# A graph network's first node stage: its own projection with the weights stationary, turned back by TensorE

## The chip, the cores and the metric

One core of one Trainium2 chip runs the whole program. The metric is the device time of one execution in microseconds. Besides the plain runs there is one profiled execution, from which all rows come: one hardware profile of every instruction on the engines, with the granted clock of TensorE and the DMA traffic.

## The reference

Four layers of a graph network on 12500 nodes of 128 features and 200000 edges, each followed by a residual addition and a layer normalization. The change touches the end of the first layer only:

```python
def _L0_gnn_ref(h, weight, bias, src, dst, rel):
    hw = jnp.einsum('ni,rio->rno', h, weight)      # 8 relations and the node's own
    msg = hw[rel, src] + bias[rel]
    agg = jax.ops.segment_max(msg, dst, num_segments=n)
    ...
    out = hw[-1] + agg + bias[-1]                  # own projection and its bias
    return jax.nn.relu(out)
x = _layernorm(x + _L0_gnn_ref(x, L0_gnn_weight, L0_gnn_bias, src, dst, edge_type_8), axis=-1)
```

The second layer begins with `h = x @ W.T + b` for every node, and this table is made in the same stage of the kernel.

## The kernel before

The program is a row of phases with a barrier between each two: a front phase, then by turns an edge pass (gathers per edge, segment operations) and a node phase. In the front phase ScalarE issues a list of small loads (weights, biases, indices; function `load` of its block, L249 and following) ahead of its first copy, and TensorE makes the table of the first layer; the nodes' features, turned so that features lie on partitions, are put to DRAM as `x_cols`.

The change lies in `node_phase` with `kind == "max"`, the stage `n1`. Nodes are taken 512 at a time (`B`), as four tiles of 128 (`T`); with padding that makes 25 steps. Most buffers are rings of four (`R`). Each engine runs its own list of functions in program order, written out flat by `run_flat`: in iteration m, an entry (f, o) does f for step m + o. Engines wait for each other by semaphores that count steps; `done(s, b)` is the count at which step s - b is through.

A step goes through these functions:

- SyncE `load`: the turned features `n_xin` (L1115) and the rows `n_x` (L1119), after the variance of four steps earlier; GpSimd `gather`: four indirect DMAs of aggregated rows (L1148), after the same.
- TensorE `own_rows` (L1187): for each tile the features are the stationary operand and the own weights the moving one, and a second matmul with one row of ones adds the bias into the same PSUM bank (L1193, L1194).
- VectorE `begin`: own rows plus scaled aggregated rows, in place in PSUM (L1275), relu and residual (L1278), statistics (L1241, L1245), variance (L1247).
- ScalarE `root` (L1384), VectorE `end` (L1254, L1255), ScalarE `norm_x` (L1393, four pieces of 128 columns with scale and bias from columns).
- TensorE `turn`: four transposes of the normalized rows (L1174); ScalarE `flip`: the copy out of PSUM (L1418); TensorE `multiply`: four products with the next layer's weights (L1183); VectorE `make`: bias and copy to the table (L1356, two pieces of 256 columns).
- SyncE `store`: the normalized rows (L1123) and the table's rows (L1129).

The orders are: TensorE `own_rows` of step m+1, `turn` and `multiply` of m-1; ScalarE `norm_x` and `flip` of m-1, `root` of m; VectorE `end` of m-1, `make` of m-2, `begin` of m; SyncE `load` of m+3, `store` of m-2. An FP32 matmul shows as two records in the trace, a transpose as one.

PSUM holds in this stage two banks of own rows, two of transposes and four of products, all eight.

Of the kernel before, what the change touches and what calls it, by code (L numbers as in the profile page):

```python
# [27 lines left out]
P = 128  # L28
# [23 lines left out]
def done(s, back=0):  # L52


    return s.n + (CREDIT + 1 - back)
# [72 lines left out]
def front_phase(K, table0, x_cols):  # L128
# [11 lines left out]
    K.upper = sb(c, "upper", [P, P])  # L140
    K.w0 = sb(c, "w0", [P, (RELS0 + 1) * P])
    K.b0 = sb(c, "b0", [P, (RELS0 + 1) * P])
    K.w1t = sb(c, "w1t", [P, P])
    K.b1 = sb(c, "b1", [P, P])
    K.w2 = sb(c, "w2", [P, 2 * P])
# [23 lines left out]
    with ExitStack() as t:  # L169
# [40 lines left out]
        in_rows, in_marks, stored = K.sem(t, "i_in_rows"), K.sem(t, "i_in_marks"), K.sem(t, "i_stored")  # L210
        i_made, iotas, i_chain = K.sem(t, "i_made"), K.sem(t, "i_iotas"), K.sem(t, "i_chain")
        block = K.phase(t)
        LOADS = 16

        def in_slot(k):

# [28 lines left out]
        @block.scalar  # L245
        def _(act):
            half = RELS0 // 2

            def load(dst_, src_):  # L249
                act.dma_start(dst_, src_).then_inc(loaded, 16)  # L250

            act.dma_start(K.w0[:, half * P:].rearrange("i (r o) -> i r o", o=P),
                          io["w0"][half:].rearrange("r i o -> i r o")).then_inc(w_loaded, 16)
            act.dma_start(ids[:, :], io["rule_ids"].rearrange("(k a) -> k a", a=1)).then_inc(ids_in, 16)
            load(w1[:, :], io["w1"])
            load(K.b1[:, :], io["b1"].partition_broadcast(P))
            load(K.w2[:, 0:P], io["w2"])
            load(al[:, :], io["attn_l"].rearrange("h (f a) -> (h f) a", a=1))
            load(ar[:, :], io["attn_r"].rearrange("h (f a) -> (h f) a", a=1))
            load(K.b2[:, :], io["b2"].partition_broadcast(P))  # L260
            load(K.wr[:, :].rearrange("i (r o) -> i r o", o=P), io["wr"].rearrange("r i o -> i r o"))
            load(K.wkq[:, 0:P], io["wk"][0:P, :])
            load(K.wkq[:, P:2 * P], io["wq"])
            load(wk2[:, :], io["wk"][P:2 * P, :])
            load(wk3[:, :], io["wk"][2 * P:3 * P, :])
            load(K.bq[:, :], io["bq"].partition_broadcast(P))
            load(bk[:, :], io["bk"].rearrange("(f a) -> f a", a=1))
            load(K.b3[:, :], io["b3"].partition_broadcast(P))
            load(K.gamma[:, :], io["gamma"].partition_broadcast(P))
            load(K.beta[:, :], io["beta"].partition_broadcast(P))  # L270
            for a, b in ((src, io["src_t"]), (rel8, io["rel8_t"]), (rel32, io["rel32_t"]), (dst, io["dst_t"])):
                act.dma_start(a[:, :], b).then_inc(in_rows, 16)
            for a, b in ((cur, io["dst"][1:EP + 1]), (prev, io["dst"][0:EP]), (flat32, io["rel32"])):
                act.dma_start(a[:, :], b.rearrange("(p j) -> p j", p=P)).then_inc(in_marks, 16)

            def flip(s):
                act.wait_ge(flat, s.n + 1)
                if s.n >= R:
                    act.wait_ge(product, T * (s.n - R + 1))
                    act.wait_ge(s_xt[s.k], 16 * s.turn)  # L280
                act.activation(xt[s.k][:, :], pt[s.n % 2][:, :], ACT.Copy).then_inc(flipped, 1)

            def put_tables(s):
                if s.n == 10:
                    act.wait_ge(i_made, 1)
                    act.dma_start(K.idx0, rel8[:, :]).then_inc(stored, 16)
                    act.dma_start(K.idx3, rel32[:, :]).then_inc(stored, 16)
                if s.n == 17:
                    act.wait_ge(i_made, 2)
                    for a, b in ((keep, K.keep), (cap, K.cap), (relb, K.rel)):  # L290
                        act.dma_start(b.rearrange("(p j) -> p j", p=P), a[:, :]).then_inc(stored, 16)

            run_flat(N, R, [(flip, 0), (put_tables, 0)])
            act.wait_ge(stored, 16 * 5)
# [732 lines left out]
def node_phase(K, name, kind, rows_in, x_in=None, x_out=None, self_in=None, table=None,  # L1027
# [18 lines left out]
    with ExitStack() as t:  # L1046
# [6 lines left out]
        xin = ring("xin", (P, B)) if kind == "max" else None  # L1053
        rows = ring("rows", (P, T, width))
        own = [K.bank(t, f"{name}_own{k}") for k in range(2)] if kind in ("max", "sum") else None
        steps = {"max": "y", "sum": "y", "gat": "vwy", "lse": "uvw", "mix": "uvwzy"}[kind]
        u, v, w_, y, z = (ring(n) if n in steps else None for n in "uvwyz")
        recip = ring("recip", (P, T, HEADS)) if kind == "gat" else None
# [10 lines left out]
        projected, wided = S("projected"), S("wided")  # L1069
        h = ring("h", (P, T, cols)) if makes else None  # L1070
        pt = [K.bank(t, f"{name}_pt{k}") for k in range(2)]
        pm = [K.bank(t, f"{name}_pm{k}") for k in range(4)] if makes else None
        s_ld = [S(f"ld{k}") for k in range(R)]
        s_rows = [S(f"rows{k}") for k in range(R)]
        s_sc = [S(f"sc{k}") for k in range(R)]
# [16 lines left out]
        free = S("free")  # L1092
        block = K.phase(t)
        owned = S("owned")
        owned_used = S("owned_used")

        def rows_of(ap, s):
# [11 lines left out]
        def _(sp):  # L1109
            def load(s):  # L1110

                hold(sp, free, varied[NORMS - 1] if NORMS else projected, done(s, R) if NORMS else halves(s, R))
                if kind == "max":
                    hold(sp, free, owned, done(s, R))
                    sp.dma_start(xin[s.k][:, :], self_in[:, s.n * B:(s.n + 1) * B]).then_inc(s_ld[s.k], 16)  # L1115
                if kind == "lse":
                    sp.dma_start(xt[s.k][:, :], xt_in[:, s.n * B:(s.n + 1) * B]).then_inc(s_ld[s.k], 16)
                else:
                    sp.dma_start(x[s.k][:, :, :], rows_of(x_in, s)).then_inc(s_ld[s.k], 16)  # L1119
# [49 lines left out]
        def _(pe):  # L1169
# [7 lines left out]
            def multiply(s):  # L1177
                pe.wait_ge(flipped, done(s))
                w = {"max": K.w1t, "sum": K.w2, "gat": K.wkq}[kind]
                pe.wait_ge(made, done(s, 2))  # L1180
                for j in range(T):
                    bank, at = pm[2 * (s.k % 2) + j // 2], (j % 2) * cols
                    ins = pe.matmul(bank[:, at:at + cols], xt[s.k][:, j * P:(j + 1) * P], w[:, 0:cols],  # L1183
                                    start=True, stop=True)
                ins.then_inc(product, 1)

            def own_rows(s):  # L1187
                pe.wait_ge(s_ld[s.k], 16 * n_ld * (s.turn + 1))
                pe.wait_ge(owned_used, done(s, 2))
                at = slice(RELS0 * P, (RELS0 + 1) * P)  # L1190
                for j in range(T):
                    q = slice(j * P, (j + 1) * P)
                    pe.matmul(own[s.k % 2][:, q], xin[s.k][:, q], K.w0[:, at], start=True, stop=False)  # L1193
                    ins = pe.matmul(own[s.k % 2][:, q], K.ones[0:1, :], K.b0[0:1, at], start=False, stop=True)  # L1194
                ins.then_inc(owned, 1)

            def project(s):
# [15 lines left out]
                pe.sem_inc(product, CREDIT)  # L1213
            if kind == "max":
                pe.sem_inc(owned, CREDIT)
                run_flat(N, R, [(own_rows, 1), (turn, -1), (multiply, -1)])
            elif kind == "gat":
                run_flat(N, R, [(turn, -1), (multiply, -1), (project, -2)])
            elif kind == "lse":
                run_flat(N, R, [(project, 0)])  # L1220
            elif makes:
                run_flat(N, R, [(turn, -1), (multiply, -1)])

        @block.vector
        def _(dve):
# [121 lines left out]
            def make(s):  # L1347
                if scatters:
                    dve.wait_ge(s_sc[s.k], 16 * T * s.turn)
                dve.wait_ge(s_st[s.k], 16 * n_st * s.turn)  # L1350
                dve.wait_ge(product, done(s))
                for q in range(2):
                    bank = pm[2 * (s.k % 2) + q][:, 0:2 * cols].rearrange("p (t c) -> p t c", t=2)
                    here = h[s.k][:, 2 * q:2 * q + 2, :]
                    if kind == "max":
                        ins = dve.tensor_tensor(here, bank, K.b1[:, :].unsqueeze(1).to_broadcast([P, 2, P]), ALU.add)  # L1356
                    elif kind == "sum":
                        ins = dve.tensor_copy(here, bank)
                    else:
                        dve.tensor_copy(here[:, :, 0:P], bank[:, :, 0:P])  # L1360
                        ins = dve.tensor_tensor(here[:, :, P:2 * P], bank[:, :, P:2 * P],
                                                K.bq[:, :].unsqueeze(1).to_broadcast([P, 2, P]), ALU.add)
                ins.then_inc(made, 1)
# [17 lines left out]
        def _(act):  # L1381
# [25 lines left out]
            def log(s):  # L1407
                act.wait_ge(s_rows[s.k], 16 * T * (s.turn + 1))
                act.wait_ge(fresh, done(s, R))
                act.activation(w_[s.k][:, :, :], rows[s.k][:, :, P:2 * P], ACT.Ln).then_inc(logged, 1)  # L1410

            def flip(s):
                act.wait_ge(turned, done(s))
                act.wait_ge(product, done(s, R))
# [29 lines left out]
                run_flat(N, R, [(log, 0), (widen, -1)])  # L1444
            elif kind == "gat":
                run_flat(N, R, [(flip, -1), (root, 0), (widen, -2)])
            elif makes:
                run_flat(N, R, [(norm_x, -1), (flip, -1), (root, 0)])
            else:
# [73 lines left out]
```

## Time and profile before

| what | value |
|---|---|
| median of 3 runs | 12725.56 us (12724.08 to 12725.62) |
| profiled execution, its own time | 12719.74 us |
| its span, first to last instruction | 12717.7 us |
| mean granted TensorE clock of the span | 0.758 |
| TensorE busy, whole span | 7704.8 us (61%) |
| VectorE busy, whole span | 8638.0 us (68%) |
| GpSimd busy, whole span | 8841.9 us (70%) |
| ScalarE busy, whole span | 4821.3 us (38%) |
| stage n1, first load to last store issued | 2211.3 to 2452.5 us |

The shares over the whole span are means over eleven phases with different limits, so a single stage has to be read from its own windows. In the rows, PE is TensorE's matmuls, PEld its weight loads, DVE VectorE, ACT ScalarE, POOL GpSimd and SPq, ACTq the DMA issues of SyncE and ScalarE. A clock of 0.50 is 1.2 GHz, 1.00 is 2.4 GHz. An arrow names what ended the idle time of an engine before a row.

### The profile page before, as it was taken

The numbers are of one execution on the slowest core, as the hardware profiler recorded it, in microseconds if no ns is written. First come the engines' busy times: TensorE is split into PE (matmuls) and PEld (weight loads), VectorE is DVE, ScalarE is ACT, GpSimd is POOL, SyncE is SP. The second block draws the span as 40 slices with busy tenths as digits, with TensorE's granted clock in tenths as the row PEclk, the third lists the DMA queues.
The fourth block names the chain that finished last, engine by engine and source line by source line (L and its number), as shares of the span: only waits on it lengthen the run. The fifth ranks groups of instructions, "written<-read, shape, count | busy, mean of one in ns | idle before, by whom it ended". The sixth has DMA issues, their size and how long they took to land. (4 is left out here: it accounts for less than half of the span.)

```text
span 12717.7 us, 176940 instructions
## 1 busy us (share of the span) xinstructions
PE 7704.8 (61%) x32797; PEld 4922.6 (39%) x32797; DVE 8638.0 (68%) x12201; ACT 4821.3 (38%) x9291; POOL 8841.9 (70%) x8654
## 2 busy tenths in 40 slices
PE   7444444733333346666666677888888876666662
PEld 3333333533333334444444433444444424444441
DVE  5545544322222259999999968999999917777767
ACT  0111111211111125555555546666666643333334
POOL 2777777477777778888888865555555567777775
PEclk8555555555555568888888899999999988888886
DMA  8555555466666645555555588888888878989885
GB/s 278 131 132 132 131 132 129 141 185 184 184 185 184 176 124 138 139 138 139 138 139 138 138 282 263 282 281 281 282 281 282 276 278 249 256 254 257 252 249 153
DMA packets 3078227, 2542.02 MB, mean 200 GB/s; under 512 B 556964, under 2 KB 2682664, under 8 KB 3078120
## 3 DMA queue, kind: packets, MB, share of 16 engines
q1 hardware_dynamic: 1617840, 1025.35, 28.8%
q10 hardware_dynamic: 1182168, 941.99, 22.4%
q0 software_dynamic: 278112, 573.54, 18.5%
q8 instruction: 33, 0.54, 0.0%
q14 instruction: 74, 0.61, 0.0%
HBM read 1370.76 MB, written 1168.89 MB: 200 GB/s over the span
## 5 line engine op out<-in xcount | busy, mean ns | idle before, releaser
L670 POOL DMA_INDIRECT e_g<-table,e_ix x6272 | 6576.4, 1049 | 2762.0 <-issue 1804.3
L690 PE MATMUL e_pg<-ident,e_g 128*128 128x128 f32 x7840 | 1714.9, 358 | 3074.4 <-DMA e_g<-table,e_ix 2297.6
L690 PEld LDWEIGHTS e_pg<-ident,e_g 128*128 128x128 f32 x7840 | 1144.0, 180 | 3579.2 <-issue 1839.4
L993 ACT ACTIVATE e_out<-e_po 128x512 f32<-128x512 f32 x1960 | 1160.1, 592 | 3605.7 <-PE e_po L730 3504.9
L670 POOL DMA_INDIRECT e_g<-table_rel,e_ix x1568 | 1479.6, 944 | 560.0 <-issue 450.6
L730 PE MATMUL e_po<-ident,e_o 128*128 128x128 f32 x7840 | 1611.6, 344 | 18.5 <-ACT e_out L996 8.4
L878 DVE TENSOR_TENSOR_SCAN e_o<-e_keepr,e_o,e_pg 128x512 f32<-128x512 bf16 x392 | 501.8, 1280 | 1465.0 <-PE e_pg L690 1465.0
L730 PEld LDWEIGHTS e_po<-ident,e_o 128*128 128x128 f32 x7840 | 1283.8, 184 | 533.0 <-issue 491.8
L878 DVE TENSOR_TENSOR_SCAN e_o<-e_capr,e_o,e_pg 128x512 f32<-128x512 bf16 x392 | 501.7, 1280 | 982.4 <-PE e_pg L690 943.4
L701 PE MATMUL e_pf<-ident,e_first 128*128 128x128 f32 x4704 | 843.6, 309 | 427.5 <-DVE e_spread L781 377.0
L711 PE MATMUL e_ps<-e_gs,left 128*128 128x512 f32 x784 | 513.0, 741 | 900.2 <-DVE e_spread L781 897.8
L781 DVE TENSOR_TENSOR_SCAN e_spread<-e_capr,e_spread,e_pf 128x512 f32<-128x512 bf16 x784 | 991.4, 1265 | 29.1 <-issue 14.6
L701 PEld LDWEIGHTS e_pf<-ident,e_first 128*128 128x128 f32 x4704 | 647.8, 161 | 803.6 <-DVE e_spread L781 477.5
L781 DVE TENSOR_TENSOR_SCAN e_pf<-e_capr,e_pf 128x512 f32<-128x512 bf16 x392 | 506.3, 1292 | 613.4 <-PE e_pf L701 599.2
L983 ACT ACTIVATE e_a<-e_d 128x512 f32<-128x512 f32 x392 | 246.9, 630 | 1410.3 <-DVE e_d L884 1404.2
L724 PE MATMUL e_ps<-e_a,quarter 128*128 128x512 f32 x784 | 553.3, 798 | 24.6 <-ACT e_at L988 23.3
L956 ACT ACTIVATE e_grow<-e_d 128x512 f32<-128x512 f32 x784 | 489.2, 624 | 183.8 <-DVE e_d L830 181.8
L847 DVE TENSOR_TENSOR_SCAN e_ss<-e_grow,e_ss,e_ps 128x512 f32<-128x512 f32 x392 | 501.7, 1280 | 77.5 <-ACT e_ps L965 68.1
L804 DVE TENSOR_TENSOR_SCAN e_mprev<-e_sc,e_mprev,e_capr 128x512 f32<-128x512 f32 x392 | 503.4, 1284 | 30.4 <-DVE e_sc L796 20.0
L818 DVE TENSOR_TENSOR_SCAN e_mprev<-e_ps,e_mprev,e_capr 128x511 f32<-128x511 f32 x392 | 502.1, 1281 | 14.0
L712 PE MATMUL e_ps<-e_spread,ident 128*128 128x512 f32 x784 | 511.6, 742 | 0.0
L940 ACT ACTIVATE e_t<-e_ps 128x512 f32<-128x512 f32 x392 | 234.3, 598 | 727.8 <-PE e_ps L712 727.5
(191 smaller groups left out, 14217.2 us busy)
## 6 DMA issues: line engine op xcount, KB each, us to landing
rows<-e_out ACTq DMA_DIRECT2D x1176, 256.0 KB
e_first<-first_rows SPq DMA_DIRECT2D x1176, 256.0 KB
e_capr<-cap SPq DMA_DIRECT2D x1568, 128.0 KB
rows_rel<-e_out ACTq DMA_DIRECT2D x392, 512.0 KB
rows_gat<-e_out ACTq DMA_DIRECT2D x392, 264.0 KB
table_rel<-n_wide ACTq DMA_DIRECT2D x200, 512.0 KB
e_g<-table,e_ix POOLq DMA_INDIRECT x6272
e_keepr<-keep SPq DMA_DIRECT2D x784, 128.0 KB, 3.8
```

The lines of the kernel that those rows point to most:

```text
L670: pool.indirect_dma_start(g[s.k][:, j, :], None, table, bass.IndirectOffsetOnAxis(ix[s.k][:, j:j + 1], 0)).then_inc(s_g[s.k], 16)
L690: ins = pe.transpose(bank[:, j * P:(j + 1) * P], g[s.k][:, j, :], K.ident[:, :])
L701: ins = pe.transpose(pf[s.k % NF][:, j * P:(j + 1) * P], first[s.k][:, j, :], K.ident[:, :])
L711: pe.matmul(bank[:, :], K.left[:, :], gs[s.k][:, :], start=True, stop=False)
L712: pe.matmul(bank[:, :], K.ident[:, :], spread[s.k][:, :], start=False, stop=True).then_inc(scored, 1)
L724: pe.matmul(bank[:, :], K.quarter[:, :], a[s.k][:, :], start=True, stop=True).then_inc(scored, 1)
L730: ins = pe.transpose(po[0][:, j * P:(j + 1) * P], o[s.k][:, j * P:(j + 1) * P], K.ident[:, :])
L781: dve.tensor_tensor_scan(out[:, :], cap[s.k][:, :], pf[s.k % NF][:, :], carry[:, B - 1:B], ALU.min, ALU.max).then_inc(filled, 1)
L804: dve.tensor_tensor_scan(mprev[s.k][:, :], sc[:, B * s.k:B * (s.k + 1)], cap[s.k][:, :], mprev[s.prev][:, B - 1:B], ALU.max, ALU.min).then ...
L818: dve.tensor_tensor_scan(mprev[s.k][:, 1:B], ps[s.k % NS][:, 0:B - 1], cap[s.k][:, 1:B], mprev[s.k][:, 0:1], ALU.max, ALU.min).then_inc(ma ...
L878: dve.tensor_tensor_scan(o[s.k][:, :], mark[s.k][:, :], pg[s.k % NG][:, :], o[s.prev][:, B - 1:B], op0, op1).then_inc(scanned, 1)
L993: ins = act.activation(out[s.k][:, :, 0:P], po[0][:, :].rearrange("p (t f) -> p t f", f=P), ACT.Copy)
```

## The change

For `kind == "max"` alone, `own_rows` is split in three. `own_product` (TensorE, two steps ahead) takes the own weights as the stationary operand and 512 columns of the turned features as the moving one; the result lies in one new PSUM bank with features on partitions. `flip_own` (ScalarE) copies it to SBUF and adds the bias, which is now one value per partition, a column `K.b0own` loaded in the front phase. `own_rows` (TensorE, one step ahead) turns it back with four transposes into the two banks that VectorE reads as before. The products of `multiply` take one bank a step, not two (two banks in all, not four), and `make` reads them in one instruction of 512 columns. SyncE's loads wait for `own_made`, not for `owned`.

```diff
@@ front_phase
+    K.b0own = sb(c, "b0own", [P, 1])
...
-        LOADS = 16
+        LOADS = 17
...
             load(K.b1[:, :], io["b1"].partition_broadcast(P))
+            load(K.b0own[:, :], io["b0"][RELS0:RELS0 + 1, :].rearrange("r f -> f r"))
@@ node_phase
+        ownt = K.bank(t, f"{name}_ownt") if kind == "max" else None
+        own_sb = ring("own_sb", (P, B)) if kind == "max" else None
...
-        pm = [K.bank(t, f"{name}_pm{k}") for k in range(4)] if makes else None
+        pm = [K.bank(t, f"{name}_pm{k}") for k in range(2 if kind == "max" else 4)] if makes else None
...
-                    hold(sp, free, owned, done(s, R))
+                    hold(sp, free, own_made, done(s, R))
...
-                    bank, at = pm[2 * (s.k % 2) + j // 2], (j % 2) * cols
+                    if kind == "max":
+                        bank, at = pm[s.k % 2], j * cols
+                    else:
+                        bank, at = pm[2 * (s.k % 2) + j // 2], (j % 2) * cols
...
+            def own_product(s):
+                pe.wait_ge(s_ld[s.k], 16 * n_ld * (s.turn + 1))
+                pe.wait_ge(own_flipped, done(s, 1))
+                pe.matmul(ownt[:, :], K.w0[:, RELS0 * P:(RELS0 + 1) * P], xin[s.k][:, :],
+                          start=True, stop=True).then_inc(own_made, 1)
+
             def own_rows(s):
-                pe.wait_ge(s_ld[s.k], 16 * n_ld * (s.turn + 1))
+                pe.wait_ge(own_flipped, done(s))
                 pe.wait_ge(owned_used, done(s, 2))
-                at = slice(RELS0 * P, (RELS0 + 1) * P)
                 for j in range(T):
                     q = slice(j * P, (j + 1) * P)
-                    pe.matmul(own[s.k % 2][:, q], xin[s.k][:, q], K.w0[:, at], start=True, stop=False)
-                    ins = pe.matmul(own[s.k % 2][:, q], K.ones[0:1, :], K.b0[0:1, at], start=False, stop=True)
+                    ins = pe.transpose(own[s.k % 2][:, q], own_sb[s.k][:, q], K.ident[:, :])
                 ins.then_inc(owned, 1)
...
-                run_flat(N, R, [(own_rows, 1), (turn, -1), (multiply, -1)])
+                pe.sem_inc(own_made, CREDIT)
+                run_flat(N, R, [(own_product, 2), (turn, -1), (own_rows, 1), (multiply, -1)])
...
+                if kind == "max":
+                    dve.tensor_tensor(h[s.k][:, :, :], pm[s.k % 2][:, :].rearrange("p (t c) -> p t c", t=T),
+                                      K.b1[:, :].unsqueeze(1).to_broadcast([P, T, P]), ALU.add).then_inc(made, 1)
+                    return
...
+            def flip_own(s):
+                act.wait_ge(own_made, done(s))
+                act.wait_ge(owned, done(s, R))
+                act.activation(own_sb[s.k][:, :], ownt[:, :], ACT.Identity,
+                               bias=K.b0own[:, 0:1]).then_inc(own_flipped, 1)
...
+            elif kind == "max":
+                act.sem_inc(own_flipped, CREDIT)
+                run_flat(N, R, [(norm_x, -1), (flip_own, 2), (flip, -1), (root, 0)])
```

## Rows read from the trace of the kernel before

**Rows 1.** Windows, first node stage: stretch, length, engines' busy us (count), clock, DMA.

```profile
2240.00:2280.00 40.00, 37.25 (x122) 27.43 (x121) 17.62 (x77) 9.36 (x24) 17.51 (x19) 0.50 0.49 139
```

**Rows 2.** Timeline of one step: start, us, engine, line, operation, count, idle before.

```profile
2308.61 2.07 PE L1183 MATMUL n_pm<-w1t,n_xt 128*128 128x128 f32 x8 [0.69 <-ACT n_xt L1418]
...
2310.47 0.64 PE L1193 MATMUL n_own<-w,n_xin 128*128 128x128 f32 x2
2310.79 0.76 DVE L1356 TENSOR_TENSOR n_h<-n_pm,b 128x256 f32<-128x256 f32 x2 [1.74 <-PE n_pm L1183]
...
2314.89 0.17 DVE L1247 TENSOR_SCALAR n_var<-n_mv 128x4 f32<-128x4 f32 x1
...
2315.61 0.43 SPq L1119 DMA_DIRECT2D n_x<-in_x  x1
...
2316.10 1.11 PE L1174 MATMUL n_pt<-ident,n_xn 128*128 128x128 f32 x4
...
2317.25 0.60 ACT L1418 ACTIVATE n_xt<-n_pt 128x512 f32<-128x512 f32 x1 [6.43 <-PE n_pt L1174]
...
2317.90 2.07 PE L1183 MATMUL n_pm<-w1t,n_xt 128*128 128x128 f32 x8 [0.69 <-ACT n_xt L1418]
```

**Rows 3.** Timeline, VectorE's first addition of the first and of the last step.

```profile
2221.64 1.13 DVE L1275 SCALAR_TENSOR_TENSOR n_own<-n_rows,ninv,n_own 128x128 f32<-128x128 f32 x4 [11.89 <-DMA n_rows<-rows,nidx]
...
2441.57 1.12 DVE L1275 SCALAR_TENSOR_TENSOR n_own<-n_rows,ninv,n_own 128x128 f32<-128x128 f32 x4
```

**Rows 4.** Groups by line of the stage: count, busy us, mean ns, idle before, releaser.

```profile
L1194 PEld LDWEIGHTS n_own<-b,ones 1*128 1x128 f32 x200 | 49.7, 306 | 22.5 <-issue 22.5
```

**Rows 5.** Timeline of the front stage: loads ahead of 512-column records, transposes.

```profile
27.72 0.34 PEld L334 LDWEIGHTS n_pm<-w,n_xt 128*128 128x128 f32 x1 [0.52 <-issue]
28.58 0.34 PEld L334 LDWEIGHTS n_pm<-w,n_xt 128*128 128x128 f32 x1 [0.52 <-issue]
...
32.61 0.19 PEld L334 LDWEIGHTS n_pm<-w,n_xt 128*128 128x128 f32 x1 [0.24 <-issue]
33.04 0.19 PEld L334 LDWEIGHTS n_pm<-w,n_xt 128*128 128x128 f32 x1 [0.24 <-issue]
...
35.61 0.60 PE L325 MATMUL n_pt<-ident,n_x 128*128 128x128 f32 x4
```

**Rows 6.** Timeline of the stage's last step.

```profile
2445.00 0.17 DVE L1247 TENSOR_SCALAR n_var<-n_mv 128x4 f32<-128x4 f32 x1
...
2445.65 0.16 DVE L1255 SCALAR_TENSOR_TENSOR n_shift<-n_mv,n_rdev 128x4 f32<-128x4 f32 x1
...
2445.93 1.65 ACT L1393 ACTIVATE n_xn<-n_y,n_shift,n_rdev 128x128 f32<-128x128 f32 x4 [0.52 <-DVE n_shift L1255]
...
2447.63 1.12 PE L1174 MATMUL n_pt<-ident,n_xn 128*128 128x128 f32 x4 [2.78 <-ACT n_xn L1393]
...
2449.43 2.07 PE L1183 MATMUL n_pm<-w1t,n_xt 128*128 128x128 f32 x8 [0.69 <-ACT n_xt L1418]
...
2451.62 0.76 DVE L1356 TENSOR_TENSOR n_h<-n_pm,b 128x256 f32<-128x256 f32 x2 [5.13 <-PE n_pm L1183]
```

**Rows 7.** Timeline, first and last of one step's four gathers.

```profile
2306.04 0.94 POOL L1148 DMA_INDIRECT n_rows<-rows,nidx  x1 [4.62 <-DVE n_var L1247]
...
2309.77 0.94 POOL L1148 DMA_INDIRECT n_rows<-rows,nidx  x1 [0.30 <-issue]
```

**Rows 8.** Windows of the front stage and of the second node stage.

```profile
80.00:100.00 20.00, 19.18 (x50) 8.31 (x49) 16.35 (x23) 1.37 (x3) 0.00 (x0) 1.00 0.98 353
...
4460.00:4480.00 20.00, 13.84 (x43) 10.09 (x44) 12.94 (x51) 7.56 (x19) 15.43 (x16) 0.72 0.58 167
```

**Rows 9.** Line 1119's loads in the first node stage.

```profile
DMA to landing us min/median/max: 3.4/3.5/7.1
```

**Rows 10.** Line 1119's loads in the third node stage.

```profile
DMA to landing us min/median/max: 3.4/5.2/6.7
```

**Rows 11.** Timeline of the front stage, one small load of a column.

```profile
3.64 0.58 ACTq L250 DMA_DIRECT2D al<-in_attn_l  x1
```

More of the change, by code:

```diff
@@ L1094, in node_phase @@
         owned = S("owned")
+        own_made, own_flipped = S("own_made"), S("own_flipped")
         owned_used = S("owned_used")
@@ L1354, in make @@
                     here = h[s.k][:, 2 * q:2 * q + 2, :]
-                    if kind == "max":
-                        ins = dve.tensor_tensor(here, bank, K.b1[:, :].unsqueeze(1).to_broadcast([P, 2, P]), ALU.add)
-                    elif kind == "sum":
+                    if kind == "sum":
                         ins = dve.tensor_copy(here, bank)
```

## The prediction, written before the change was run

> **What bounds the kernel now.** I read the windows of the stage first, then the timeline of one step, the two ends of the stage and its groups by line. The change touches one stage of the whole run: the first node stage, 25 steps of 512 nodes. In its windows TensorE is busy for more than 37 of 40 us while VectorE has 17.6 and ScalarE 9.4, and the granted clock is 0.50, the 1.2 GHz level [rows 1]. The timeline confirms that TensorE has the stage: every step repeats one pattern without a gap but one. The own projection runs from 2310.47 to 2316.10, 5.63 us; the four transposes start there, and the products start at 2317.90, 1.80 us later, because they wait for ScalarE's copy of the transposes; the eight product records take the 1.86 us from 2308.61 to 2310.47 [rows 2]. 5.63 + 1.80 + 1.86 = 9.29 us a step. VectorE's first addition of own rows starts at 2221.64 in the first step and at 2441.57 in the last one [rows 3]: 219.93 us over 24 intervals, 9.16 on average. What lies ahead of the first (loads and gathers landing) and behind the last (one step's chain) is not TensorE's repeated load, so I count 24 intervals and not 25 steps.
>
> **What the change removes.** All 16 records of the own projection, 5.63 us a step, with the switching between a 128-row and a 1-row matmul: before the pieces of the bias the weight loads stood idle 22.5 us over 100 pairs, 0.23 each [rows 4].
>
> **What it adds on TensorE.** One matmul of 512 columns in FP32 is two records. At 1.2 GHz the front stage's records of the same shape follow each other at 27.72 and 28.58, which is 0.86 us, and at 2.4 GHz at 32.61 and 33.04, which is 0.43 [rows 5]: 1.72 or 0.86 us a step. The four transposes back are the operation of the four that are there already; I price them like the product records, 1.86 / 8 = 0.23 each at 1.2 GHz [rows 2], so 0.93. At 2.4 GHz four transposes show 0.60 us with the tail of the last one [rows 5]; half of 0.23 each, 0.47, is an estimate from the product records.
>
> **TensorE's new step at 1.2 GHz.** The order becomes: product of 512 columns, transposes of the layer's output, transposes back of the own rows, products. The 0.69 us in which TensorE waited for ScalarE's copy is inside the 1.80 above; now the transposes back (0.93) lie in it: 0.93 + 0.93 = 1.86, against 1.80 until the copy is there, so that wait is gone. 1.72 + 1.86 + 1.86 = 5.44 us.
>
> **What is late next.** Four loops have to fit as well.
> - VectorE with ScalarE's root: from the start of the table's addition at 2310.79 to the end of the variance at 2315.06 it is 4.27 us [rows 2]; from the variance's end (2445.17) to the end of the shift (2445.81) 0.64 us in the last step, where nothing else is in the way [rows 6]. Together 4.91. The two additions of 256 columns become one of 512, which saves at most 0.1 us; I count nothing.
> - GpSimd: four gathers between 2306.04 and 2309.77, so 3.73 / 3 = 1.24 each, 4.97 us a step [rows 7]. Now it waits 4.62 us a step for a free buffer; at a step of 5 us it would wait for nothing, and it is the floor under every gain on TensorE.
> - Two steps round all engines: shift end to normalization 0.12, normalization 1.65, 0.05 to the transposes, then 1.86 to the products, 2.07 for them, 0.12 to the table's addition [rows 2, 6], and 4.91 as above: 10.78 for two steps, 5.39. At 2.4 GHz the transposes and the copy take 0.60 + 0.69 and the products about half, 1.03: 9.17, or 4.6 a step.
> - ScalarE gets one copy of 512 columns more. The existing one is 0.60 us [rows 2]; the bias read from a column is not in this form in the trace, and the nearest row with such operands is the normalization, 1.65 us for four pieces of 128 columns [rows 6]. Between 0.60 and 1.65 I take 0.65, nearest to the row of the same shape. It lies behind the normalization and ahead of the layer's copy in ScalarE's order, while TensorE does the 1.11 us of transposes that this copy waits for anyway, so it costs nothing; at 1.65 it would hold the copy 0.5 us and the products with it.
>
> So the step is 5.44 us if the clock stays at 1.2 GHz (TensorE) and 4.97 if it is at 2.4 (GpSimd, with VectorE at 4.91 right behind).
>
> **The clock.** In this stage it was 0.50 throughout, with TensorE busy 93% [rows 1]. But its matmuls were not back to back: there was the gap of 0.23 us ahead of each bias [rows 4]. In the front stage, where the records of 512 columns follow each other without a gap, it rose from 1.2 to 2.4 GHz within 5 us [rows 5] and stayed there, 1.00 [rows 8]. In the second node stage, with pauses in every step, it went up and down, 0.72 on average [rows 8]. The new step at 1.2 GHz leaves no gap, so I expect a rise; at 2.4 GHz half of each step is empty, so I expect falls. I take the middle of 4.97 and 5.44, 5.2 us. The Trainium skill (TensorE: Matmul & The Clock Gate, section "Loop structure matters more than you think") says that the loop nest decides whether matmuls stay warm: back to back they do, with waits between bursts they go cold. The rows of the front stage agree for the rise; taken as it stands for the whole stage, the rule would make it 4.97 us a step.
>
> **Loads and the front stage.** The own matmul of a step is now issued two steps ahead, not one, and waits for both loads of that step, which SyncE issues only after the variance of four steps earlier. From that variance's end (2315.06) to the issue of the second load (2315.61) it is 0.55 us [rows 2], its landing takes 3.5 us in this stage [rows 9]. The loop over three steps is 0.55 + 3.5 + 1.72 + 1.80 + 2.07 + 0.12 + 4.27 = 14.0, or 4.7 a step: hidden. The DMA share of 0.49 at 9.29 us becomes 0.49 x 9.29 / 5.2 = 0.88, near the third node stage's, where the same line's landing took 5.2 [rows 10]; then the loop is 15.7, or 5.2: just hidden. SyncE's wait for buffers is now on the early matmul, not on the transposes back, so it ends earlier. The bias column is one more small load in ScalarE's list of the front stage, ahead of the first copy there, which TensorE waits for; its neighbour of the same form takes 0.58 us to issue [rows 11]. I add 0.5 us, with 0 and 0.6 as bounds. Nobody waits for its landing by itself: it is counted among the loads that are needed only in the third step. No other stage runs other instructions; a halving of the product banks from four to two keeps two steps of them, since a step's 512 columns now share one bank.
>
> **Sum.** 24 x (9.164 - 5.2) = 95.1 us less, 0.5 more: 94.6. The profiled execution took 12719.74 us (span 12717.7), which makes 12625; it lies 5.8 us under the median of the runs, 12725.56, and I forecast for the median: 12631 us. What a measurement of this kernel can tell from no change is about 0.2%, 25 us.
>
> **Rivals.**
> - The clock is at 2.4 GHz all through: step 4.97, 24 x 4.19 = 100.7, so 12725.56 - 100.7 + 0.5 = 12625 us. For it: the front stage. Against it: half-empty steps at that level. It is also what the skill's rule would give.
> - The clock stays at 1.2: step 5.44, 24 x 3.72 = 89.4, 12637 us. For it: nothing in this stage has raised it so far.
> - The early matmul waits for its loads: from a landing of 5.8 us the three-step loop passes 5.44. With 6.7, the longest in the third node stage [rows 10], it is 17.2 / 3 = 5.74: 24 x 3.42 = 82.2, 12644 us. For it: the DMA share; against it: only a tail is that slow.
> - Each change of operation on TensorE keeps the 0.23 us that the old pairs showed [rows 4]: four of them, 5.44 + 0.92 = 6.36, 24 x 2.80 = 67.3, 12659 us. Against it: from the products to the own matmuls there is no such gap now.
> - Slower: the new order locks the stage to one step in flight. TensorE stands at the early matmul, the transposes behind it can't start, ScalarE stands at the new copy ahead of the layer's copy. The whole chain of a step is 10.8 us, and with matmul, copy and transposes back 1.72 + 0.65 + 0.93 in line it is 14.1: 24 x 4.94 = 118 us more, 12844. It decides from a step over 9.16, that is from a landing of 17 us in the loop over three steps; the longest row is 7.1 [rows 9]. Only a dependence that I overlooked brings it.
> - The gain is eaten by a loss elsewhere, since tiles move by a few bytes: nothing in the profile speaks for it.
>
> **How the numbers follow.** Forecast 0.40; clock high 0.20; clock low 0.17; late loads 0.10; gaps 0.06; slower 0.04; eaten up 0.03. The first five are all over 0.2% faster: 0.93. Eaten up is no change, 0.03; the lock is slower, 0.04. The range takes in the first five, with the bounds on both sides (4.91 by VectorE alone gives 12624): 12620 to 12659.
>
> **What would show it.** Right: 24 intervals of VectorE's first addition in about 125 us; no records of the bias row; two records of 512 columns, four and four transposes and eight products a step; GpSimd's wait for the variance nearly gone; DMA share near 0.9. A granted clock of 0.50 and a TensorE without idle time mean the 1.2 GHz sum; clock 1.00 and gathers 1.24 us apart mean the floor. TensorE idle ahead of the 512-column record with a load as releaser means late loads. The prediction is wrong if a step is over 6 us or under 4.9, or if another stage moves by over 10 us.

## The result, and the profile after

The changed kernel takes 12620.22 us, median of 6 runs (12616.21 to 12641.69), against 12724.82 us, median of 6 runs of the kernel before beside it: 104.6 us less, a ratio of 0.9921 with a 95% interval of 0.9909 to 0.9934. The forecast was 12631 us in 12620 to 12659; the time lies 0.2 us above the range's lower end. The profiled execution has a span of 12614.4 us, 103.3 less than before.

The windows of the stage come first (columns as in [rows 1]):

```profile
2240.00:2260.00 20.00, 15.21 (x73) 9.95 (x72) 16.28 (x67) 12.10 (x28) 15.12 (x17) 0.84 0.90 259
2280.00:2300.00 20.00, 14.97 (x77) 9.20 (x76) 17.04 (x71) 12.35 (x30) 15.12 (x17) 0.93 0.97 283
```

TensorE went from 93% busy to 75 or 76%, at a granted clock of 0.84 and 0.93 and not 0.50. VectorE has 16.3 to 17.0 of 20 us, and GpSimd 15.12 with its 0.30 us pauses not counted. The DMA share went from 0.49 to 0.90 and 0.97. VectorE's first addition of the first and the last step, as in [rows 3]:

```profile
2220.76 1.13 DVE L1288 SCALAR_TENSOR_TENSOR n_own<-n_rows,ninv,n_own 128x128 f32<-128x128 f32 x4 [11.73 <-DMA n_rows<-rows,nidx]
...
2340.61 1.12 DVE L1288 SCALAR_TENSOR_TENSOR n_own<-n_rows,ninv,n_own 128x128 f32<-128x128 f32 x4
```

119.85 us for 24 intervals, 4.99 each, where it was 219.93 and 9.16: 100.1 us. From barrier to barrier the stage takes 144.9 us, not 245.6; no other stage changed by more than 5.7 us (the last edge pass, 2042.4 after 2048.1). One step in the timeline of TensorE, as in [rows 2]:

```profile
2274.71 1.02 PE L1198 MATMUL n_ownt<-n_xin,w 128*128 128x512 f32 x2
...
2277.51 0.66 PE L1179 MATMUL n_pt<-ident,n_xn 128*128 128x128 f32 x4 [1.78 <-ACT n_xn L1408]
...
2278.01 0.60 PE L1206 MATMUL n_own<-ident,n_own_sb 128*128 128x128 f32 x4
...
2278.86 1.68 PE L1191 MATMUL n_pm<-w1t,n_xt 128*128 128x128 f32 x8 [0.25 <-ACT n_xt L1439]
...
2280.33 2.03 PE L1198 MATMUL n_ownt<-n_xin,w 128*128 128x512 f32 x2
```

The row to look at is the one with 1.78 us, in which TensorE now waits for ScalarE's normalization. VectorE still waits for TensorE's products at times, 2.2 us in five waits between 2235 and 2335 us. The two records of 512 columns take 1.02 us where the granted clock was 1.00 and 2.03 where it was 0.50. The groups of the stage (as in [rows 4]) and its waits (who waited for whom: us, times, longest):

```profile
L1153 POOL DMA_INDIRECT n_rows<-rows,nidx x100 | 94.4, 944 | 36.8 <-issue 30.2 <-DVEq L1385 6.6
L1198 PE MATMUL n_ownt<-n_xin,w 128*128 128x512 f32 x50 | 35.3, 797 | 11.3 <-DMA n_x<-in_x 10.0 <-ACT n_own_sb L1430 1.3
L1430 ACT ACTIVATE n_own_sb<-n_ownt,b0own 128x512 f32<-128x512 f32 x25 | 16.9, 676 | 23.3 <-PE n_ownt L1198 23.2
L1206 PEld LDWEIGHTS n_own<-ident,n_own_sb 128*128 128x128 f32 x100 | 12.2, 145 | 1.8 <-issue 1.8
```

```profile
PEld n_pt L1179 <- ACT n_xn L1408: 41.0, 20, 2.8
POOL n_rows L1153 <- issue: 24.7, 81, 0.3
```

GpSimd's idle time is its 0.30 us pause between two gathers (30.2 us) and the barrier; no gather waited for the variance, as the first of a step did for 4.62 us before [rows 7]. The first and the last gather of the stage:

```profile
2210.72 0.94 POOL L1153 DMA_INDIRECT n_rows<-rows,nidx  x1 [6.58 <-DVEq L1385]
...
2334.32 0.94 POOL L1153 DMA_INDIRECT n_rows<-rows,nidx  x1 [0.30 <-issue]
```

Between them lie 99 intervals of 1.248 us, so four need 4.99.

### The profile page after: what moved, and what is told of

It reads as the page before. It is cut to its first block and busy times, and to the rows that moved or that the text cites. A ratio compares the mean times of both kernels' runs of the same rounds, so it can differ in the third digit from the quotient of the medians.

```text
span 12614.4 us, 176493 instructions
## 1 busy us (share of the span) xinstructions
PE 7582.8 (60%) x32547; PEld 4807.5 (38%) x32547; DVE 8636.1 (68%) x12176; ACT 4836.4 (38%) x9316; POOL 8842.5 (70%) x8654
```

## The experiments

The question is what sets 4.99 us now, and which part of the change brought it. Whole times can't tell such edits apart: among the profiled executions the last edge pass alone, with the same instructions, takes 2017 to 2043 us from the first to the last of its loads of `keep` marks (L655; L653 in the kernel before). So each run is read by its pace, the mean of the 24 intervals of VectorE's first addition, and its whole time is given only as a check.

**The bias matmuls left out of the kernel before**

```diff
-                    pe.matmul(own[s.k % 2][:, q], xin[s.k][:, q], K.w0[:, at], start=True, stop=False)
-                    ins = pe.matmul(own[s.k % 2][:, q], K.ones[0:1, :], K.b0[0:1, at], start=False, stop=True)
+                    ins = pe.matmul(own[s.k % 2][:, q], xin[s.k][:, q], K.w0[:, at], start=True, stop=True)
```

> The kernel before, with the four matmuls that add the own bias left out (so the own bias is missing from the output); orientation, copies and order are as before. Theory S (the alternation of 128-row and 1-row matmuls was the cost, not the orientation): the own projection becomes eight records of 0.23 us like the products, 1.86 + 1.80 + 1.86 = 5.52 us a step at 1.2 GHz, 4.99 (four gathers of 1.247) if the clock rises; 24 intervals of 5.0 to 5.5, 88 to 100 us under the kernel before. Theory O (stationary weights and one matmul of 512 columns are what brings it): the weight pieces keep their 0.72 us a pair, 4 x 0.72 + 1.80 + 1.86 = 6.5 us a step, 63 us under the kernel before.

The pace is 5.12 us (ratio of the whole 0.9924, 0.9907 to 0.9940), in the range of theory S. TensorE's timeline:

```profile
2286.99 1.73 PE L1193 MATMUL n_own<-w,n_xin 128*128 128x128 f32 x8
2288.77 0.65 PE L1174 MATMUL n_pt<-ident,n_xn 128*128 128x128 f32 x4
2290.11 1.16 PE L1183 MATMUL n_pm<-w1t,n_xt 128*128 128x128 f32 x8 [0.69 <-ACT n_xt L1417]
```

The eight own records follow each other like products, 1.73 us at a clock that changes under them, where the sixteen took 5.63. The old orientation without the bias is 3.1 us over the stage behind the changed kernel (24 x 0.13). The wait of 0.69 for the copy is still there, as nothing lies in it.

**The four bias matmuls put into one**

```diff
+                pe.matmul(own[s.k % 2][:, :].rearrange("p (t f) -> p t f", f=P), K.ones[0:1, :],
+                          K.b0[0:1, at].unsqueeze(1).to_broadcast([1, T, P]), start=True, stop=False)
                 for j in range(T):
                     q = slice(j * P, (j + 1) * P)
-                    pe.matmul(own[s.k % 2][:, q], xin[s.k][:, q], K.w0[:, at], start=True, stop=False)
-                    ins = pe.matmul(own[s.k % 2][:, q], K.ones[0:1, :], K.b0[0:1, at], start=False, stop=True)
+                    ins = pe.matmul(own[s.k % 2][:, q], xin[s.k][:, q], K.w0[:, at], start=False, stop=j == T - 1)
```

> The kernel before, with the four bias matmuls of a step put together into one of 512 columns ahead of the four of the features; orientation and order as before. Theory S: two changes between 1-row and 128-row a step and not eight; at 1.2 GHz 1.72 + 0.46 + 5.52 = 7.7 us a step, 35 us under the kernel before; if the denser stream raises the clock as it does in the changed kernel, 5.0 to 5.5, 88 to 100 us under. Theory O: the pairs keep 0.72, 1.72 + 2.88 + 1.80 + 1.86 = 8.3 at 1.2 GHz, 21 us under.

The pace is 5.31 us (0.9929, 0.9913 to 0.9946): 92.6 us of the 100.1 come from this edit of three lines, without another bank, another copy, or the transposes back.

```profile
2287.25 2.07 PE L1191 MATMUL n_own<-b,ones 1*128 1x512 f32 x2
2289.25 2.08 PE L1195 MATMUL n_own<-w,n_xin 128*128 128x128 f32 x8
2291.12 1.06 PE L1174 MATMUL n_pt<-ident,n_xn 128*128 128x128 f32 x4
2292.87 1.16 PE L1183 MATMUL n_pm<-w1t,n_xt 128*128 128x128 f32 x8 [0.69 <-ACT n_xt L1419]
2293.96 1.12 PE L1191 MATMUL n_own<-b,ones 1*128 1x512 f32 x2
```

The step in the fence takes 6.7 us, its bias, own and transpose records at 1.2 GHz; its products and the next bias run at 2.4. So theory S holds here too, and the clock rises without the new orientation. Two things can be told apart in this step. At the lower clock bias and own records take 3.87 us (2287.25 to 2291.12), where the alternating sixteen took 5.63: 1.76 us less with the same columns. With 1.80 and 1.86 that would make a step of 7.53 us, 42 us off the stage; the rest of the 92.6 came with the higher clock (0.74 to 0.90 in the four windows from 2240 to 2320 us). Why the clock rose is not shown.

**The own matmul twice**

```diff
+                pe.matmul(ownt[:, :], K.w0[:, RELS0 * P:(RELS0 + 1) * P], xin[s.k][:, :],
+                          start=True, stop=True)
                 pe.matmul(ownt[:, :], K.w0[:, RELS0 * P:(RELS0 + 1) * P], xin[s.k][:, :],
                           start=True, stop=True).then_inc(own_made, 1)
```

> The changed kernel, with the own matmul of 512 columns issued twice into the same bank. Theory F (the stage now runs at the pace of the gathers, 4 x 1.247 = 4.99 us, and TensorE has slack): the pace stays at 5.0 to 5.1 us, within 3 us of the changed kernel, and the granted clock rises from 0.84. Theory C (4.99 is the mean of a chain through TensorE that takes 4.77 at the higher and 5.42 at the lower clock): 0.86 us a step more at 2.4 GHz and up to 1.72 at 1.2: pace 5.8 to 6.7, 20 to 41 us over the changed kernel.

The pace is 5.00 us, with the intervals at 4.99 one after another; whole time 0.9924 (0.9907 to 0.9941). A window, and one step of GpSimd and VectorE:

```profile
2300.00:2320.00 20.00, 16.23 (x83) 9.88 (x82) 17.34 (x69) 12.10 (x28) 15.12 (x17) 1.00 0.92 264
```

```profile
2304.87 0.94 POOL L1153 DMA_INDIRECT n_rows<-rows,nidx  x1 [0.30 <-issue]
2305.00 0.38 DVE L1260 BATCH_NORM_AGGREGATE n_mv<-n_stats 128x2 f32<-128x6 f32 x4
2305.41 0.39 DVE L1262 TENSOR_SCALAR n_var<-n_mv 128x4 f32<-128x4 f32 x1
...
2306.12 0.94 POOL L1153 DMA_INDIRECT n_rows<-rows,nidx  x1 [0.30 <-DVE n_var L1262]
```

The clock is now 1.00 throughout, and 0.86 us more work a step on TensorE cost nothing: theory C falls in its simple form, TensorE has slack. The gathers again follow each other at 1.248 us. The fence shows how VectorE keeps the gathers' pace: its variance takes 0.39 us, not 0.17 [rows 2], and ends with the gather beside it (2305.41 + 0.39 = 2305.80, 2304.87 + 0.94 = 2305.81). The next gather starts after its usual 0.30 us, so it loses nothing.

**The table's addition in two pieces again**

```diff
-                    dve.tensor_tensor(h[s.k][:, :, :], pm[s.k % 2][:, :].rearrange("p (t c) -> p t c", t=T),
-                                      K.b1[:, :].unsqueeze(1).to_broadcast([P, T, P]), ALU.add).then_inc(made, 1)
+                    bank = pm[s.k % 2][:, :].rearrange("p (t c) -> p t c", t=T)
+                    for q in range(2):
+                        ins = dve.tensor_tensor(h[s.k][:, 2 * q:2 * q + 2, :], bank[:, 2 * q:2 * q + 2, :],
+                                                K.b1[:, :].unsqueeze(1).to_broadcast([P, 2, P]), ALU.add)
+                    ins.then_inc(made, 1)
```

> The changed kernel, with the table's addition in two instructions of 256 columns again. Theory F: VectorE gets 0.07 to 0.1 us a step more and has 0.1 to 0.2 of slack: pace 4.99 to 5.05. Theory C: the addition lies in the chain, +0.1 a step, pace 5.1, 2.4 us more.

The pace is 4.98. VectorE's fastest intervals grow from 4.77 to 4.83 us and the mean does not follow: this part of the change brought nothing. (The one whole time, 12638.79 us, has 2035.6 us in the last edge pass, 18.7 over the changed kernel's.)

**Three gathers a step**

```diff
-                for j in range(T):
+                for j in range(T if kind != "max" or s.turn == 0 else T - 1):
                     pool.indirect_dma_start(rows[s.k][:, j, :], None, rows_in,
...
-                dve.wait_ge(s_rows[k], 16 * T * (s.turn + 1))
+                dve.wait_ge(s_rows[k], 16 * (T + (T - 1) * s.turn) if kind == "max" else 16 * T * (s.turn + 1))
```

> The changed kernel, with three gathers a step and not four after the first four steps (the fourth tile's aggregated rows are then those of four steps earlier, so the first layer's output is not the reference's). Theory F (gathers set the pace): the pace falls to what VectorE's loop and the clock allow, 4.7 to 4.9 us, 3 to 7 us under the changed kernel. Theory C (the chain through TensorE and VectorE sets it): the pace stays at 4.95 to 5.1.

The pace falls to 4.83 us, with most intervals at 4.77, and GpSimd waits for VectorE again:

```profile
PEld n_pt L1179 <- ACT n_xn L1408: 36.4, 17, 2.5
PE n_pt L1179 <- ACT n_xn L1408: 20.8, 16, 1.6
POOL n_rows L1153 <- DVE n_var L1260: 19.3, 15, 1.5
```

A quarter of the gathers gone gives 4.0 us over the stage, since VectorE's loop is right behind, at 4.77. The whole time has a ratio of 0.9920 (0.9904 to 0.9937).

**The table's copy on ScalarE**

```diff
+            def make_here(s):
+                act.wait_ge(s_st[s.k], 16 * n_st * s.turn)
+                act.wait_ge(product, done(s))
+                act.activation(h[s.k][:, :, :], pm[s.k % 2][:, :].rearrange("p (t c) -> p t c", t=T),
+                               ACT.Copy).then_inc(made, 1)
...
-                run_flat(N, R, [(end, -1), (make, -2), (begin, 0)])
+                run_flat(N, R, [(end, -1), (begin, 0)] if kind == "max" else [(end, -1), (make, -2), (begin, 0)])
...
-                run_flat(N, R, [(norm_x, -1), (flip_own, 2), (flip, -1), (root, 0)])
+                run_flat(N, R, [(norm_x, -1), (flip_own, 2), (flip, -1), (make_here, -2), (root, 0)])
```

> The changed kernel, with the table's copy out of PSUM moved from VectorE to ScalarE, without the second layer's bias (so the bias is missing from its table). VectorE's loop loses 0.6 us and no longer waits for the products. Theory F: the pace stays at 4.99, since the gathers set it. Theory C: the chain over two steps loses the addition and VectorE's wait: pace 4.2 to 4.7, 7 to 19 us under the changed kernel.

The pace is 4.92 us, 0.08 less, where theory C asked for 4.2 to 4.7 (whole time 0.9919, 0.9902 to 0.9936). The gathers did not get faster, still 1.248 us each; the 1.9 us over the stage are the last step's addition, which starts 4.4 us after the last gather and not 6.3. VectorE has become fast enough to stand at the gathers:

```profile
POOL n_rows L1153 <- issue: 19.8, 65, 0.3
ACT n_dev L1399 <- DVE n_var L1260: 12.9, 14, 1.7
DVE n_own L1288 <- DMA n_rows<-rows,nidx: 11.9, 14, 1.8
```

**Both**

> The last two edits together: three gathers a step and the table's copy on ScalarE without its bias. Gathers take 3.74 us a step, VectorE's loop 4.2 to 4.3. Theory F with VectorE right behind the gathers: pace 4.2 to 4.5, 12 to 19 us under the changed kernel, and more than the two single edits bring together. Theory C: no more than the second edit alone.

The edits are the last two together. The pace is 4.44 us: 13.3 us over the stage, against 4.0 and 1.9 for the single edits. The whole time has a ratio of 0.9910 (0.9894 to 0.9927), which can't be told from the others. Two limits stand side by side, and each edit alone only uncovers the other. Now the loads are late, which was a rival for the change itself:

```profile
PEld n_ownt L1198 <- DMA n_x<-in_x: 17.9, 17, 1.7
PE n_ownt L1198 <- DMA n_x<-in_x: 14.6, 16, 1.5
```

The DMA share is 1.00 to 1.01 in the windows of this run, and its granted clock 1.00. Three gathers need 3.74 us, so at 4.44 it is no longer the gathers that set the pace; whether VectorE's loop (4.29 in the fastest intervals) or the loads hold it above that was not separated.

**Epsilon in ScalarE's square root, and the changed kernel again**

```diff
-                dve.tensor_scalar(var[n][k][:, :], mv[n][k][:, :, 1], EPS, None, ALU.add).then_inc(varied[n], 1)
+                dve.sem_inc(varied[n], 1)
...
-                act.activation(dev[n][s.k][:, :], var[n][s.k][:, :], ACT.Sqrt).then_inc(rooted[n], 1)
+                act.activation(dev[n][s.k][:, :], mv[n][s.k][:, :, 1], ACT.Sqrt,
+                               bias=K.eps[:, 0:1]).then_inc(rooted[n], 1)
```

> The changed kernel, in all node stages with the addition of epsilon to the variance moved from VectorE into the bias of ScalarE's square root; the result is the same. In the first node stage this takes the operation away that stood at 0.39 us and not 0.17 whenever a gather was being issued. Theory F (the number of gathers sets the pace, the lock of VectorE's variance to the gather is only how it shows): the pace there stays at 4.9 to 5.0. Theory L (the stall of the variance itself sets the pace): it falls to 4.6 to 4.75, since VectorE's loop of 4.77 loses 0.17 and the stall. In the last node stage, where VectorE is busy 18.4 of 20 us, two such additions a step go: 25 x 0.4 = 10 us, under either theory. Over the whole, 8 to 15 us under the changed kernel.

> The changed kernel itself, beside the run before on the same chip: pace of the first node stage 4.95 to 5.05, 95 to 110 us under the kernel before.

The pace is 5.01 without the variance's addition and 4.99 in the changed kernel beside it, with the gathers at 1.249 us and without a wait for VectorE in both; the whole takes 12621.14 and 12628.78 us, with ratios of 0.9918 (0.9905 to 0.9932) and 0.9919 (0.9906 to 0.9933), which is no difference. Theory L falls: the lock is how VectorE comes to the gathers' pace, not what sets it. My 10 us in the last node stage did not come: from barrier to barrier it takes 194.0 us where the changed kernel has 194.2. VectorE's timeline there without the addition:

```profile
12500.11 0.38 DVE L1258 BATCH_NORM_AGGREGATE n_mv<-n_stats 128x2 f32<-128x6 f32 x4
12500.72 1.14 DVE L1326 SCALAR_TENSOR_TENSOR n_u<-n_rows,ninv,b 128x128 f32<-128x128 f32 x4 [0.23 <-DVE n_mv L1258]
```

The next instruction starts 0.61 us after the aggregates, as VectorE stands 0.23 us for the signal. With the addition it started 0.52 after them (12503.45 and 12503.97 in the changed kernel): the addition of 0.17 us lay in a gap that is there without it. No version here beats the changed kernel clear of noise with its output kept.

## Why the prediction was right, and which term was off

- TensorE as the bound before, and the 24 intervals: right, 9.16 us became 4.99, and 100.1 us of the 103.3 of the spans lie in this stage.
- The operations' prices: right. Two records of 512 columns take 1.02 us at the higher clock and 2.03 at the lower one with their tail, where 0.86 and 1.72 without it were counted. The copy with the bias takes 0.676 us, not 0.65. Gaps between the operations don't show (weight loads of the transposes back idle 1.8 us in all). The 0.23 us of [rows 4] are idle time of the weight loads and not of the matmuls; four of them make 0.9 us a step, and one bias matmul in place of four took 1.76 us a step away at the same clock.
- The wait for ScalarE's copy shrank from 0.69 to 0.25 us and did not vanish: at 2.4 GHz the transposes back are too short to fill it. It is in TensorE's slack.
- **The mis-sized term: the step of 5.2 us.** I had the floor, 4.97, and TensorE at 1.2 GHz, 5.44, and took the middle because I expected a clock that changes. The clock did change, 0.83 to 0.93, and the step was 4.99 all the same. The intervals show why a middle is no sum: the third to the tenth alternate between 4.77 (VectorE's loop) and 5.25 to 5.42 (VectorE waits about 0.5 us for products), a mean of 5.1, but the gathers ran ahead in their four buffers meanwhile and VectorE won it back. The doubled matmul, with the clock at 1.00 and the same pace, shows that a higher clock would bring nothing more here. 24 x 0.21 = 5.0 us of the gain were missed by this, and the time lies 10.8 us under the forecast of 12631, of which the remaining 5.8 are of the size by which the medians of the changed kernel differ (12620.22 and 12628.78). So it is luck that the time still fell into the range, by 0.2 us. The step is that of the rival with the high clock, 4.97, but not for its reason: the clock was not high all through.
- The rows behind my expectation of a changing clock were read too narrowly. The 0.72 of the second node stage [rows 8] is the highest of its twelve windows; in the eight from 4500 to 4660 us the clock was 0.50, and GpSimd was busy for 15.1 to 15.4 of 20 us there, as it is now in the first node stage.
- The rule on the loop nest from the Trainium skill (TensorE: Matmul & The Clock Gate, section "Loop structure matters more than you think"), by which matmuls back to back stay warm and long waits between them let TensorE go cold, stood in the prediction for the higher clock all through and for 4.97. The trace agrees with that time and not with that clock: it was 0.83 to 0.93 in the four windows from 2240 to 2320 us, and TensorE's matmuls waited up to 1.9 us for the normalization.
- VectorE's loop: 4.77 us in its fast steps, not 4.91. 0.06 of it is the addition in one piece, which I had put at nothing; it brought nothing either.
- Loads: right. 9.64 of the 10.0 us for which TensorE's matmuls waited for them lie ahead of the first step, and the DMA share is 0.88 to 0.97 (0.88 foretold). The rival of late loads came true only at a pace of 4.4.
- The small load in the front stage: not to be seen. The first copy there starts at 26.44 with it, 26.06 without, but over all the runs it starts between 25.2 and 26.6 with it and 25.7 and 26.1 without.
- What the prediction did not ask: whether the new orientation was needed. Of the 100.1 us, 97.0 come if the bias matmuls are merely left out (9.16 to 5.12), and 92.6 if they are made one, partly through the clock. My own row of the 0.23 us gaps pointed there.

## What to carry to other kernels

When a stage has one busy engine, work out the loops of all others before pricing its relief: the gain ends at the next one, and it can't be read as a mean between two limits, as buffers let the slower steps be won back. Two limits that lie 0.2 us apart hide each other, so an experiment on one alone shows little; take both away at once. And try the smallest part of an edit first: here the matmuls with one row were most of the cost, directly and through the clock that rose without them, and one matmul a step in their place gives most of the gain.

## What the runs showed of the hardware that I had not expected

- VectorE's variance, an addition of a constant over 4 columns, takes up to 0.40 us in place of 0.17 when it starts in the last part of a gather on GpSimd. In all runs of this stage that keep it, one that started 0.54 to 0.75 us after a gather's start ended 1 to 11 ns before that gather did; in the run with the doubled matmul these were 20 of 25 steps. One that started inside a gather but up to 0.50 us after its start took 0.17 to 0.19:

```profile
2274.39 0.94 POOL L1153 DMA_INDIRECT n_rows<-rows,nidx  x1 [0.30 <-issue]
...
2274.89 0.17 DVE L1260 TENSOR_SCALAR n_var<-n_mv 128x4 f32<-128x4 f32 x1
```

The Trainium skill (SBUF — State Buffer, section "Who interferes with whom") says that `tensor_scalar` can take the pair of ports that VectorE shares with GpSimd, and that whoever issues first blocks the other for the whole instruction. The trace agrees in that VectorE is held until the gather's end, but only in about the last 0.4 of the gather's 0.94 us; that the ports are the cause was not tried. When the addition was removed, the pace stayed.

- A matmul with one row between matmuls with 128 costs more than its own streaming: sixteen such alternating records take 5.63 us at 1.2 GHz [rows 2], while the same columns as one bias matmul and eight records of 128 rows take 3.87 at that clock. Whether the difference comes from the weight loads' rows or from something else was not tried.
- The granted clock stood at 1.00 in all four windows from 2240 to 2320 us when TensorE was given more to do, with the own matmul issued twice, and at 0.83 to 0.93 in the changed kernel. More work is not the whole account: the run with both edits had 1.00 there too, and the changed kernel run again had 0.83, 1.00, 0.91 and 0.91.
